# Keeping the row sums of a recurrence in PSUM instead of SBUF

**Trace summary.** The page is one execution under the profiler, slowest core; times in us unless marked ns, Lnnn a source line. Parts: engine busy times, 40 slices in busy tenths (PEclk is TensorE's granted clock), DMA queues, the critical chain, the costliest instruction groups (busy, mean ns, idle before and its releaser), DMA issues. The chain is left out here.

```text
span 1564.1 us, 19229 instructions
## 1 busy us (share of the span) xinstructions
PE 1166.5 (75%) x5948; PEld 890.9 (57%) x5948; DVE 1241.0 (79%) x2137; ACT 412.8 (26%) x713; POOL 849.2 (54%) x634
## 2 busy tenths in 40 slices
PE   8999958878745677667775372588988889889885
PEld 6888845555521222222221261488988889889884
DVE  3666665799985999999998787498898888888862
ACT  2333313555550000000000231334333333343330
POOL 0000000122137999999998663577777677677661
PEclk9999968989887999999999575699889889888897
DMA  3232220101015211222200312255545545455432
GB/s 101 82 89 85 82 74 7 41 34 67 34 60 96 41 21 20 40 40 40 41 7 9 99 64 105 94 182 167 174 130 161 165 144 161 142 166 158 124 100 68
DMA packets 131982, 137.47 MB, mean 88 GB/s; under 512 B 56292, under 2 KB 116328, under 8 KB 131816
## 3 DMA queue, kind: packets, MB, share of 16 engines
q1 hardware_dynamic: 114408, 122.85, 25.5%
q0 software_dynamic: 8832, 12.06, 4.3%
q10 hardware_dynamic: 8704, 2.10, 0.9%
HBM read 113.65 MB, written 25.43 MB: 89 GB/s over the span
## 5 line engine op out<-in xcount | busy, mean ns | idle before, releaser
L1623 POOL TENSOR_TENSOR ffn_w<-raw,ffn_w 128x2048 fp32r<-128x2048 f32 x45 | 242.7, 5394 | 77.3 <-ACT ffn_w L1718 76.9
L1682 PE MATMUL ps_ffn<-ffn_xT,ffn_w 128*128 128x256 f32 x2208 | 278.4, 286 | 5.8 <-DVE ffn_hid_f L1767 4.4
L1682 PEld LDWEIGHTS ps_ffn<-ffn_xT,ffn_w 128*128 128x128 f32 x2208 | 272.1, 195 | 6.4 <-DVE ffn_hid_f L1767 4.6
L1693 PE MATMUL ps_ffn<-ffn_w,ffn_hid 128*128 128x256 f32 x1104 | 184.0, 343 | 78.2 <-issue 76.1
L1693 PEld LDWEIGHTS ps_ffn<-ffn_w,ffn_hid 128*128 128x128 f32 x1104 | 179.9, 253 | 82.2 <-issue 82.2
L1000 PE MATMUL ps_scan<-scan_outer,ident 128*128 128x512 f32 x256 | 140.9, 633 | 100.7 <-DVE scan_outer L1012 100.7
L1030 DVE TENSOR_TENSOR scan_prod<-ps_scan,scan_vec 128x1024 f32<-128x1024 f32 x128 | 155.3, 1213 | 6.6 <-PE ps_scan L1000 6.6
L1773 DVE TENSOR_TENSOR ffn_hid<-ffn_hid_f,ffn_hid 128x512 fp32r<-128x512 f32 x92 | 157.3, 1710 | 3.2
L1000 PEld LDWEIGHTS ps_scan<-scan_outer,ident 128*128 128x128 f32 x256 | 43.0, 193 | 188.4 <-DVE scan_outer L1012 182.9
L1729 ACT ACTIVATE ffn_silu<-ps_ffn 128x512 f32<-128x512 f32 x92 | 54.9, 597 | 348.9 <-PE ps_ffn L1682 348.9
L997 PE MATMUL ps_scan<-scan_kv,ident 128*128 128x512 f32 x256 | 139.5, 627 | 3.2 <-POOL scan_kv L954 0.4
(11 more groups left out here) (287 smaller groups left out, 2084.2 us busy)
## 6 DMA issues: line engine op xcount, KB each, us to landing
raw<-in_w SPq DMA_DIRECT2D x69, 1024.0 KB, 5.3
scan_vec<-scan_rows SPq DMA_DIRECT2D x28, 320.0 KB, 7.0
tok_xT_in<-in_xT SPq DMA_DIRECT2D x32, 256.0 KB, 2.8
tok_x_in<-in_x SPq DMA_DIRECT2D x32, 256.0 KB, 2.7
scan_rows<-mix_scan SPq DMA_DIRECT2D x8, 768.0 KB, 3.6
scan_rows<-mix_v_raw SPq DMA_DIRECT2D x8, 256.0 KB, 2.1
scan_rows<-mix_scan SPq DMA_DIRECT2D x8, 256.0 KB, 2.2
y_rows<-scan_y ACTq DMA_DIRECT2D x32, 64.0 KB, 4.7
```

The source lines that it names most:

```text
L1623: pool.tensor_tensor(parts[n][:, par, LO], raw[n][:], parts[n][:, par, HI], ALU.subtract).then_inc(lo_done[n], 1)
L1682: last = pe.matmul(ps_up[:, g % 2, f % GF, m * NT:(m + 1) * NT], w[:, par, a, k, f * P:(f + 1) * P], xT[:, par, b, k, :], start=(k == 0 an ...
L1693: last = pe.matmul(ps_y[:, t, :], hid[:, a, f, t * P:(t + 1) * P], w2[:, par, b, f, :], start=(f == 0 and q == 0), stop=(f == FC - 1 and q ...
```

**Timings so far.**

| what | value |
|---|---|
| median of 3 timed runs | 1569.49 us (1564.35 to 1570.35) |
| span of the profiled execution | 1564.1 us |
| VectorE busy over the span | 1241.0 us (79%) |
| TensorE busy over the span | 1166.5 us (75%) |
| GpSimd busy over the span | 849.2 us (54%) |
| VectorE busy in 500 to 560 us (in the recurrence) | 58.21 of 60 us |
| GpSimd busy in 500 to 560 us | 56.56 of 60 us |
| TensorE busy in 500 to 560 us | 43.72 of 60 us |

**Computes.**

```python
def step(s, inp):
    q_, w_, k_, v_, a_, b_ = inp
    sa = jnp.einsum('bhij,bhj->bhi', s, a_)
    s = s * w_[:, :, None, :] + sa[..., None] * b_[:, :, None, :] + v_[..., None] * k_[:, :, None, :]
    return (s, jnp.einsum('bhij,bhj->bhi', s, q_))
```

**Modification.** The tile `sa`, 64 fp32 numbers in each partition, is allocated in PSUM (a bank of its own) instead of SBUF. Its writer, the sum over j, and its reader, the outer product, are as before; so are all waits and the order of every engine.

```diff
         prod = sb("prod", [P, 4, 2, 2, HALF_I * GC])
         outer = sb("outer", [P, 2, HALF_I * GC])
         kv = sb("kv", [P, 4, HS * GC])
-        sa = sb("sa", [P, HS * GH])
+        sa = ctx.enter_context(nc.psum_tensor("ps_scan_sa", [P, HS * GH], F32))
         y = sb("y", [P, 2, CHUNK, GC])
```

**Effect.** New time over old: 0.9679, so faster.

| | before | sums in PSUM |
|---|---|---|
| median of 4 timed runs | 1569.51 us (1564.35 to 1570.35) | 1518.72 us (1515.45 to 1522.28) |
| ratio of the two, 95% interval | | 0.9679 (0.9657 to 0.9701) |
| span of the profiled execution | 1564.1 us | 1513.7 us |

The change takes 50.8 us off. The forecast was 1525 us; the measured time lies in its range.

A forecast was written before the change was run, and what follows sets the result against it. The recurrence was taken to be bound by the slower of VectorE's and GpSimd's cycles, VectorE's 4.9 us after the change. 64 x 0.73 = 46 us, less a few, about 44 us: 1569.5 - 44 = 1525 us, range 1516 to 1545.

The forecast's parts named there:

- the hold-up: Recurrence: VectorE's outer products, reading two SBUF operands, and GpSimd hold each other up; 1.06 and 1.04 us instead of 0.68.
- 0.38 and 0.36 us: Recurrence step: what the two outer products lose with `sa` in PSUM, each taking 0.68 us; step 4.9 us.
- block GpSimd for 0.5 us: GpSimd in the recurrence: if each outer product blocked it so, its cycle falls from 5.6 to about 4.6 us.
- The other side named in the prediction: Recurrence: GpSimd unblocked, simply slow, paces steps at 5.5 us; gain under 6 us, 1564 us; within 0.5% 0.08.
- Its addition of outer product 0 to the state: TensorE in the recurrence: 1.12 us after outer 0, just hides behind next sum and outer product, about 1.3 us.
- 64 x 0.73 us: Whole recurrence: 64 steps each 0.73 us shorter, given as 46 us.
- less a few steps: Recurrence: a few steps weren't blocked before, so the gain is about 44 us instead of 46 us.

**Why the prediction was right.**

**The main cause.** Before, VectorE's outer product and GpSimd's reading instructions held each other up, because the outer product read both its operands from SBUF. With the sums in PSUM it reads one, and both engines run free. Each of the 64 steps has two outer products; their mean went from 1,030 to 685 ns, and the step from 5.62 to 4.91 us. That the meeting with GpSimd's reads is the cause, and not the place of the operand, is shown by a kernel with both operands in SBUF in which GpSimd was busy as long but filled tiles, with single-element adds as its only reads: its outer products took 687 ns and the kernel 1520.6 us. With the sums in PSUM beside such a GpSimd it took 1522.6 us, so the change is worth nothing once GpSimd hardly reads. The Trainium skill says the same (SBUF — State Buffer, "Who interferes with whom"): a VectorE instruction with two SBUF inputs contends with a GpSimd instruction that reads SBUF, not with one that only writes it. By that rule, the trace agrees.

**Which instruction waits for which.** The prediction read the hold-up off the ends: each outer product ended 0.55 us after a GpSimd row had. The two engines behave as with a lock that passes back and forth. Before, the outer product began at 504.14, GpSimd's kv ended at 504.65, and the outer product ended at 505.20; in the meantime GpSimd's first add had begun at 504.61 and took 1.70 us, where it takes 1.26 unhindered. The fixed distance alone proves little: in the changed kernel, where nothing is held up, most outer products also end 0.53 or 0.58 us after a GpSimd row, because the two cycles have the same length. What tells is that the distance stays when the duration changes. In the kernel before, one kv ran late (667.62 to 669.62), and the outer product beside it took 1.26 us and still ended 0.55 us after it, at 670.17:

```profile
668.91 1.26 DVE L1012 TENSOR_TENSOR scan_outer<-scan_sa,scan_vec 128x512 f32<-128x512 f32 x1
```

The clearest row for GpSimd's side is an add of a single element that carried a wait in the kernel with the fills: 0.19 us alone, 0.54 us when it began 0.19 us after the start of an outer product with both operands in SBUF. With the change undone for one half only, just that half's outer product (1,046 or 963 ns) and just the GpSimd add that follows it (1,705 or 1,057 ns) were slow; the other pair stayed at about 690 and 726, or 681 and 1,261.

**The size of a step.** The prediction took 0.38 and 0.36 us, what each outer product was too long, off a step of 5.63 us and expected 4.9 us. It is 4.91 us.

**GpSimd's pace.** Here a term was mis-sized without harm. The prediction let each outer product block GpSimd for 0.5 us and expected that GpSimd's cycle of operations falls to 4.6 us. Its first add gave back 0.44 us (1,699 to 1,258 ns) and its second 0.33 (1,057 to 728 ns), so its cycle is about 5.62 - 0.77 = 4.85 us, an estimate from these rows. That leaves 0.06 us under VectorE's 4.91 us, not 0.3. After the change VectorE sets the step: with the sums in PSUM beside the fills, GpSimd was busy only 51.4 of 60 us, and the step was 4.91 us too.

Before the change it was GpSimd. Its first add began as kv ended, when its input had been ready for 0.4 us, so GpSimd waited for no product, while the outer products waited for GpSimd's rows to end. This was so in every step but the first, the last and four in which TensorE was slow (told under the sum), and in nearly every step of the two kernels with half the change undone. The prediction didn't need this, since it asked only for VectorE's cycle after the change, but it explains the half changes. With the sums of half 0 alone back in SBUF, GpSimd's first add loses 0.44 us, and 4.85 + 0.44 = 5.29 us is the step measured. With those of half 1 alone the second add loses 0.33 us, and 4.85 + 0.33 = 5.18 us is the step measured. Both together give 5.62 us. Each half alone costs 0.06 us less than its add loses, because the step can't fall under VectorE's own 4.91 us. The 4.85 us is itself taken from 5.62 less both losses; that it gives the two other steps is the test of it.

The other side named in the prediction, GpSimd setting the step at 5.5 us with a time of 1564 us, would have needed adds that don't get faster.

**TensorE.** Its addition of outer product 0 to the state was expected just to hide behind VectorE's next sum over j and outer product. It does: in the whole stretch VectorE waits 3.9 us for TensorE, all in the first step's products.

**The sum.** Forecast was a gain of 44 us, from 64 x 0.73 us (that is 46.7, the prediction wrote 46) less a few steps; measured were 50.8 us (47 to 54 by the interval of the ratio). Counted in the two profiled executions, the 62 steps from the second step's products to the last step's took 352.34 us before (495.55 to 847.89) and 304.84 after (497.55 to 802.39), 47.5 us less. Of this, 62 x 0.718 = 44.5 us is the shorter step (mean of the undisturbed steps, 5.623 and 4.905 us). The other 3.0 us are no part of the contention. Most of them come from four moments of the profiled execution before in which the granted clock of TensorE was down; a few steps that were 0.1 to 0.2 us longer, 0.4 us in all before and 0.7 after, make up the rest. Inside the first it was 0.50, which is 1.2 GHz, from 551 to 553 us. These are windows of 10 us around the four (PE, PEld, DVE, ACT, POOL busy with counts, then the clock, where 1.00 is 2.4 GHz):

```profile
548.00:558.00 10.00, 7.31 (x13) 2.71 (x12) 8.87 (x11) 0.00 (x0) 8.84 (x8) 0.83 0.00 0
616.00:626.00 10.00, 7.31 (x12) 2.64 (x13) 8.87 (x11) 0.00 (x0) 8.90 (x8) 0.83 0.00 0
701.00:711.00 10.00, 7.26 (x13) 2.68 (x13) 8.84 (x12) 0.00 (x0) 8.82 (x9) 0.83 0.00 0
786.00:796.00 10.00, 7.25 (x13) 2.57 (x12) 8.87 (x11) 0.00 (x0) 8.82 (x9) 0.83 0.00 0
```

And the timeline of the first of them, where VectorE's products wait for TensorE, whose pair of matmuls takes 1.85 instead of 1.12 us:

```profile
550.25 1.85 PE L1000 MATMUL ps_scan<-scan_outer,ident 128*128 128x512 f32 x2 [1.64 <-DVE scan_outer L1012]
...
551.90 1.91 PE L997 MATMUL ps_scan<-scan_kv,ident 128*128 128x512 f32 x2
552.14 1.23 DVE L1030 TENSOR_TENSOR scan_prod<-ps_scan,scan_vec 128x1024 f32<-128x1024 f32 x1 [0.28 <-PE ps_scan L1000]
...
554.83 1.22 DVE L1030 TENSOR_TENSOR scan_prod<-ps_scan,scan_vec 128x1024 f32<-128x1024 f32 x1 [0.74 <-PE ps_scan L1000]
```

Each such moment costs two steps 0.8 us together (6.82 and 5.26 us instead of twice 5.62), 3.3 us in all. After the change the windows of 10 us from 500 to 800 us all show a clock of 1.00, and so do those of the four experiments. Whether the change or chance did away with these moments isn't settled; the profile before is of one execution. The rest of the difference of the spans (50.4 us): the recurrence's first products came 2.0 us later than before (the granted clock of TensorE was 0.50 from 490 to 492 us, where before it was 1.00), and what lies behind the recurrence took 705.3 instead of 709.4 us. Nothing in the change touches these parts and none of the runs examined them; the spans of the changed kernel alone lie between 1513.7 and 1520.5 us.

**What to carry to other kernels.**

When a VectorE instruction that reads two SBUF tiles is about as slow as one twice its size, look at the row of GpSimd beside it: if the VectorE row ends a fixed time after the GpSimd row in front of it, also where it began early or late and so took longer or shorter, the two are waiting for each other, and both lose. A fixed distance between rows of always the same length shows nothing, since two engines in one loop have that anyway. Moving the smaller operand to a free PSUM bank then costs next to nothing (9 ns for each write here) and frees both engines; here, where both ran without a gap, that came out in the time. Cost it by the same instruction at a moment when GpSimd rests, here the first step's 0.68 us. Then check the other engine's cycle with its own losses taken off, for here GpSimd was only 0.06 us a step from setting the pace itself.

**What the runs showed of the hardware that was not expected.**

- GpSimd is held up by the read and not by the amount: an add of one element waited for the end of the outer product (0.54 instead of 0.19 us), while fills of 512 and 1,024 elements took 520 and 952 ns beside it, as they did with the sums in PSUM (525 and 951), and the outer product stayed at 687 ns.
- GpSimd's loss is less than the stretch for which it meets the outer product, by the same 0.14 or 0.15 us each time. In the kernel before, the first add began 0.59 us before the end of an outer product (504.61 and 505.20) and lost 0.44 us. The second add began 0.47 us before the end of one (rows below: 705.09 and 705.56) and lost 0.33 us. The single-element add began 0.49 us before the end (503.91 and 504.40) and lost 0.35 us. So it looks as if GpSimd does the first 0.14 us or so of an instruction while it is held up; what it does in that time no run shows.

```profile
704.53 1.03 DVE L1012 TENSOR_TENSOR scan_outer<-scan_sa,scan_vec 128x512 f32<-128x512 f32 x1
...
705.09 1.06 POOL L965 TENSOR_TENSOR scan_part<-scan_part 128x256 f32<-128x256 f32 x1
```

- The granted clock of TensorE fell four times in the profiled execution before (to 0.50 from 551 to 553 us, the first time). In the profiled executions of the other five kernels every window of 10 us from 500 to 800 us shows 1.00. What brings these moments isn't known.
